# Score product with a contiguous moving operand and its sums in key order, accumulation by piece with the 512-column matmuls first, and GpSimd's Newton steps moved between pieces

## The chip, the cores and the metric

The kernel runs on 1 core of one Trainium2 chip. The metric is the device time of one execution in microseconds (us). PE is TensorE, DVE is VectorE, ACT is ScalarE, POOL is GpSimd and SP is SyncE.

## The reference

`x` is 4096 x 256 and `adj` 4096 x 4096, all in fp32. Two layers are computed, and each ends with a residual sum and a layer norm:

```python
def gnn0(x, adj, W, b):
    return relu((adj @ x) @ W.T + b)

def gnn1(x, adj, Wq, bq, Wk, bk, Wv, bv):
    q, k, v = x @ Wq.T + bq, x @ Wk.T + bk, x @ Wv.T + bv
    a = q @ k.T / sqrt(256) + adj + adj
    return softmax(a) @ v

x = layernorm(x + gnn0(x, adj, W, b))
x = layernorm(x + gnn1(x, adj, Wq, bq, Wk, bk, Wv, bv))
```

## The kernel before

**Split operands.** Every large product runs in the type fp32r on operands that are split into a high part (HI) and a low part (LO): ACT copies the value into HI, and DVE or POOL subtract HI from the value to get LO. A product of two split operands needs three matmuls (HI x HI, HI x LO, LO x HI). Where the moving operand has 256 columns, HI and LO of it stand side by side in `rhs_split`, so one matmul of 512 columns makes the first two products and one of 256 columns the third.

**Layer 1.** For each of 32 tiles of 128 rows, `aggregate` (L460) sums over 32 blocks of 128 columns of `adj`, in 4 chunks of 8 blocks. In a chunk the matmuls go by pairs of blocks: two of 512 columns (L473), then two of 256 (L476). DVE adds bias and residual and takes the statistics of the layer norm (`first_layer`, L839, `norm_stats`, L788). Its last step writes a first guess of 1/sqrt(variance), `ln_seed` (L802). POOL makes three Newton steps of four operations each from it (L1106 to L1114) and scales the rows (L1119).

**Between the layers** the rows are transposed and the projections made: `project_z` (L505, 512 columns of `x1T_split`, contiguous) and `project_v` (L521, 256 columns of `w_split`).

**Layer 2, attention.** For a tile `t` of 128 queries the 4096 keys are taken in 4 chunks of 1024 keys:

- `score` (L549) on PE: 2 PSUM banks of 512 keys, each with 6 matmuls of 512 columns. The moving operand is read from `x1T_split` in runs of 32 columns that lie 128 columns apart (L560), so that the sums stand in PSUM in the order in which they are needed later.
- `add_adj` (L931) on DVE: one operation over both banks, 1024 columns. It adds `adj`, writes `scores` and gives the maximum. It needs both banks (`s_product`). `whole_max` (L942) then gives the bias of the exponential (L951).
- `exp` (L742) on ACT, one operation for each chunk. The first chunk waits for the bias of the whole tile.
- `deal` (L358) on SP: four DMAs for each chunk carry the exponentials to other partitions (`dealt`, two buffers). SP waits for the exponential and for the transpose that frees the buffer.
- `transpose_p` (L953) on DVE: 32 x 32 blocks, into `pT`, of which there is one.
- ACT copies `pT` into HI, two pieces of 512 columns for each chunk (L753). POOL makes the LO part of the first piece (L1174, `pT_lo`), DVE that of the second (L806, its own `pT_lo`, L962).
- `attend` (L572) on PE: `chunk_ready` waits for both LO parts of a chunk; then for each of 8 blocks of 128 keys a matmul of 512 columns (L581) and one of 256 (L583), in turn.
- `residual` (L975) on DVE and the layer norm as above; POOL scales and stores (`finish`, L1162).

**Order.** The engines' programs are written out by hand and each runs strictly in its own order. On PE a step `t` is: score(t+1, 0), attend(t-1, 2), score(t+1, 1), attend(t-1, 3), score(t+1, 2), attend(t, 0), score(t+1, 3), attend(t, 1). On DVE (`step`, L995) it is: LO of (t-1, 3), add (t+1, 0), transpose (t, 0), LO (t, 0), add (t+1, 1), transpose (t, 1), residual and statistics of t-1, LO (t, 1), add (t+1, 2), transpose (t, 2), LO (t, 2), add (t+1, 3), `whole_max` of t+1, sums, transpose (t, 3). On POOL it is LO of chunks 0, 1 and 2 of t, then the whole layer norm of t-1 with its store, then LO of chunk 3 (L1192 to L1198). The DVE work in which tile t+1 gets its maximum thus stands between the transposes of tile t.

## Time and profile before

| | us |
|---|---|
| median of 3 runs (lowest to highest) | 1208.03 (1207.43 to 1208.35) |
| the profiled execution | 1209.78 |
| its span, first to last instruction | 1208.1 |
| PE busy | 1172.8 (97%) |
| PE weight loads busy | 999.5 (83%) |
| DVE busy | 810.7 (67%) |
| POOL busy | 600.5 (50%) |
| ACT busy | 496.5 (41%) |

Layer 1 runs until about 390 us, the projections until 448 us, attention from there to the end. The page's slices show PE busy at 9 tenths all along but for the first and the last, and the granted clock at 9 tenths or more but for the last. Matmuls are pipelined and the ends of their records are modelled, so "busy" on PE says little; how fast PE works is read from the distance between the starts of its records.

### The profile page before, as it was taken

Reading aid. Unit: us, or ns where it says so; the run is one execution under the profiler, and the core shown is the slowest. Engines: PE = TensorE matmul, PEld = TensorE weight load, DVE = VectorE, ACT = ScalarE, POOL = GpSimd, SP = SyncE. Lnnn points to the kernel's source line nnn. Section 1 sums busy time; section 2 is a strip of 40 time slices with the busy share of each in tenths; the row PEclk is TensorE's granted clock in tenths of the full one; section 3 lists DMA queues with packets and bytes.
Section 4 is the critical chain, followed back from the end, with each engine's and each line's share of the span. In section 5 each row is a group of like instructions: output and inputs, shape, how many; then the busy total and the mean of one; then the engine's idle time right before and its main releaser. Section 6 shows DMA issues by size and latency. Waiting matters only on the chain.

```text
span 1208.1 us, 22226 instructions
## 1 busy us (share of the span) xinstructions
PE 1172.8 (97%) x6266; PEld 999.5 (83%) x6266; DVE 810.7 (67%) x1384; ACT 496.5 (41%) x741; POOL 600.5 (50%) x1086
## 2 busy tenths in 40 slices
PE   7999999999999998999999999999999999999985
PEld 7888888888888876888888888888888888888864
DVE  6766556656655885767667767767767767767764
ACT  6533433433332762443443343343343343343341
POOL 0277777777778520343444444444444444443443
PEclk9999999999999999999999999999999999999997
DMA  8666676676664688799899899789898789888872
GB/s 263 217 218 222 231 226 216 222 234 213 223 231 150 174 236 213 199 215 208 189 210 213 192 216 206 200 219 205 201 214 217 194 213 211 200 211 210 205 168 50
DMA packets 153000, 249.33 MB, mean 206 GB/s; under 512 B 16560, under 2 KB 111536, under 8 KB 152976
## 3 DMA queue, kind: packets, MB, share of 16 engines
q1 hardware_dynamic: 148416, 236.58, 75.2%
q0 software_dynamic: 4560, 12.46, 3.2%
q8 instruction: 12, 0.20, 0.1%
q14 instruction: 12, 0.10, 0.0%
HBM read 160.89 MB, written 20.97 MB: 151 GB/s over the span
## 4 chain that ended last, share of the span: by engine, by line
PE 55%; DVE 1%; issue 1%; POOL 1%; DMA 0%; ACT 0%; SPq 0%; ACTq 0%; DVEq 0%; POOLq 0%
PE o_bank L581 18%; PE o_bank L583 9%; PE s_pair L410 9%; PE s_pair L412 9%; PE s_pair L411 9%; DVE pT_split L806 0%; DMA dealt<-scores 0%; POOL pT_split L1174 0%; PE t_bank L569 0%; ACT pT_split L753 0%; DVE pT L958 0%; DVE scores L936 0%; SPq L364 0%; POOL normed L1119 0%; DVE pT_last L958 0%
## 5 line engine op out<-in xcount | busy, mean ns | idle before, releaser
L581 PE MATMUL o_bank<-rhs_split,pT_split 128*128 128x512 f32 x1024 | 366.4, 396 | 10.7 <-DVE pT_split L806 6.4
L1174 POOL TENSOR_TENSOR pT_split<-pT,pT_split 128x512 fp32r<-128x512 f32 x126 | 163.2, 1295 | 375.9 <-ACT pT_split L753 375.1
L473 PE MATMUL o_bank<-rhs_split,a_split 128*128 128x512 f32 x1024 | 321.7, 395 | 0.0
L583 PE MATMUL o_bank<-rhs_split,pT_split 128*128 128x256 f32 x1024 | 288.4, 282 | 0.0
L753 ACT ACTIVATE pT_split<-pT 128x512 fp32r<-128x512 f32 x252 | 145.4, 624 | 328.0 <-DVE pT L958 323.7
L581 PEld LDWEIGHTS o_bank<-rhs_split,pT_split 128*128 128x128 f32 x1024 | 193.5, 189 | 58.8 <-POOL pT_split L1174 12.7
L476 PEld LDWEIGHTS o_bank<-rhs_split,a_split 128*128 128x128 f32 x1024 | 192.4, 188 | 45.5
L679 ACT ACTIVATE a_split<-a_raw 128x1024 fp32r<-128x1024 f32 x128 | 135.5, 1061 | 207.8 <-DMA a_raw<-in_adjT 161.9
L806 DVE TENSOR_TENSOR pT_split<-pT,pT_split 128x512 fp32r<-128x512 f32 x126 | 128.8, 1022 | 118.9 <-ACT pT_split L753 118.9
L410 PE MATMUL s_pair<-x1T_split,z_tile 128*128 128x512 f32 x512 | 206.8, 404 | 1.7 <-DVE row_max_of L936 1.0
L958 DVE STREAM_TRANSPOSE pT<-dealt 128x1024 f32<-128x1024 f32 x126 | 156.5, 1242 | 74.3 <-DMA dealt<-scores 69.4
L412 PE MATMUL s_pair<-x1T_split,z_tile 128*128 128x512 f32 x512 | 204.2, 399 | 0.0
L411 PE MATMUL s_pair<-x1T_split,z_tile 128*128 128x512 f32 x512 | 203.9, 398 | 0.0
L476 PE MATMUL o_bank<-rhs_split,a_split 128*128 128x256 f32 x1024 | 201.2, 278 | 0.0
L583 PEld LDWEIGHTS o_bank<-rhs_split,pT_split 128*128 128x128 f32 x1024 | 195.3, 191 | 5.0
L746 ACT ACTIVATE scores<-scores,exp_bias 128x1024 f32<-128x1024 f32 x128 | 145.8, 1141 | 110.4 <-DVE exp_bias L951 110.4
L936 DVE CUSTOM_DVE_ANT_0 scores<-s_pair,adj_ring 128x1024 f32<-128x1024 f32 x128 | 155.5, 1215 | 10.9 <-DMA adj_ring<-in_adj 7.7
L473 PEld LDWEIGHTS o_bank<-rhs_split,a_split 128*128 128x128 f32 x1024 | 155.9, 189 | 0.0
L806 DVE TENSOR_TENSOR a_split<-a_raw,a_split 128x1024 fp32r<-128x1024 f32 x128 | 148.5, 1220 | 1.5 <-ACT a_split L679 1.4
L410 PEld LDWEIGHTS s_pair<-x1T_split,z_tile 128*128 128x128 f32 x512 | 96.2, 188 | 24.7 <-DVE row_max_of L936 1.3
L412 PEld LDWEIGHTS s_pair<-x1T_split,z_tile 128*128 128x128 f32 x512 | 96.2, 188 | 24.6
L411 PEld LDWEIGHTS s_pair<-x1T_split,z_tile 128*128 128x128 f32 x512 | 96.5, 189 | 18.9
(111 smaller groups left out, 1081.2 us busy)
## 6 DMA issues: line engine op xcount, KB each, us to landing
a_raw<-in_adjT SPq DMA_DIRECT2D x128, 512.0 KB, 6.0
adj_ring<-in_adj SPq DMA_DIRECT2D x128, 512.0 KB, 5.3
dealt<-scores SPq DMA_DIRECT2D x512, 128.0 KB, 4.1
z_scratch<-z_stage SPq DMA_DIRECT2D x32, 256.0 KB, 3.2
z_tile<-z_scratch SPq DMA_DIRECT2D x32, 256.0 KB, 4.1
x_raw<-in_xT SPq DMA_DIRECT2D x8, 512.0 KB, 4.3
resid<-in_x SPq DMA_DIRECT2D x32, 128.0 KB, 2.3
x_scratch<-normed POOLq DMA_DIRECT2D x32, 128.0 KB, 2.3
```

The source lines that it names most:

```text
L410: pe.matmul(bank, left(HI), right(HI), start=first, stop=False)
L411: pe.matmul(bank, left(HI), right(LO), start=False, stop=False)
L412: return pe.matmul(bank, left(LO), right(HI), start=False, stop=last)
L473: pe.matmul(o_bank[slot][:, :], a_split[:, slot, c, HI, cols], rhs_split[:, jt, :, :], start=(jt == 0), stop=False)
L476: done = pe.matmul(o_bank[slot][:, D:2 * D], a_split[:, slot, c, LO, cols], rhs_split[:, jt, HI, :], start=False, stop=(jt == TILES - 1))
L581: pe.matmul(o_bank[slot][:, :], pT_split[:, piece % 4, HI, k, :], rhs_split[:, jt, :, :], start=(jt == 0), stop=False)
L583: done = pe.matmul(o_bank[slot][:, D:2 * D], pT_split[:, piece % 4, LO, k, :], rhs_split[:, jt, HI, :], start=False, stop=(jt == TILES - 1))
L746: act.activation(s, s, ACT.Exp, bias=exp_bias[:, slot, :], scale=2.0, accum_out=row_sum_of[:, slot, c:c + 1]).then_inc(p_ready, 1)
L806: return dve.tensor_tensor(out, whole, hi.bitcast(F32), ALU.subtract)
L936: dve.tensor_tensor_reduce(out=scores[:, slot, c * SCW:(c + 1) * SCW], in0=s_pair[c % 2].rearrange("p b n -> p (b n)"), in1=adj_ring[:, c ...
L958: dve.transpose(turned[:, :, :].rearrange("p w (q i) -> p q w i", q=QUADS), dealt[:, c % DR].rearrange("p q (w i) -> p q w i", i=S)).then_ ...
L1174: pool.tensor_tensor(pT_split[:, PP * c % 4, LO], turned[:, 0:GT], pT_split[:, PP * c % 4, HI].bitcast(F32), ALU.subtract).then_inc(pT_lo_ ...
```

## The change

1. `score` reads the 512 columns of a bank contiguously and writes them to PSUM in 16 runs of 32, 128 apart. A bank now holds the first or second half of the keys of a chunk (the host orders `adj` to suit), and each bank signals by itself.
2. `add_adj` is two operations of 512 columns for each chunk, one for each bank, each with its own wait, each writing 4 runs of 128 columns, and each with a maximum of its own. Waits that count these operations count twice as many.
3. `aggregate` issues the 8 matmuls of 512 columns of a chunk first, then the 8 of 256 columns.
4. `attend` goes by pieces: it waits for the HI part of a piece, issues 4 matmuls of 512 columns, waits for the piece's LO part (from POOL or from DVE), then issues 4 of 256 columns.
5. POOL makes the Newton steps of a tile in attention after LO of chunk 1, and only scales and stores after LO of chunk 2; LO of chunk 3 comes last, as before.

```diff
 def aggregate(t, slot, again, chunks=range(AC), first=False):
-    for j in range(0, JA, 2):
-        for part in (HI, LO):
-            for jj in (j, j + 1):
-                ...
+    for j in range(JA):
+        pe.matmul(o_bank[slot][:, :], a_split[:, slot, c, HI, j * P:(j + 1) * P],
+                  rhs_split[:, c * JA + j, :, :], start=(c == 0 and j == 0), stop=False)
+    for j in range(JA):
+        done = pe.matmul(o_bank[slot][:, D:2 * D], a_split[:, slot, c, LO, j * P:(j + 1) * P],
+                         rhs_split[:, c * JA + j, HI, :], start=False, ...)

 def score(i, slot, c):
-    need(pe, s_ready, SC * t + c - 1)
     for b in range(2):
+        need(pe, s_ready, SB * t + 2 * c + b - 3)
         for h in range(HALVES):
-            done = three_passes(s_bank[2 * (c % 2) + b],
+            done = three_passes(s_bank[2 * (c % 2) + b].rearrange("p (a w j) -> p w a j", a=QUADS, j=S),
                                 lambda part: z_tile[:, slot, part, h, :],
-                                lambda part: x1T_split[:, h, part, :].rearrange(
-                                    "p (c w a j) -> p c a w j", c=SC, w=WC, a=QUADS, j=S
-                                )[:, c, b * QUADS // 2:(b + 1) * QUADS // 2, :, :],
+                                lambda part: x1T_split[:, h, part, c * SCW + b * BANK:
+                                                       c * SCW + (b + 1) * BANK]
+                                .rearrange("p (w a j) -> p w a j", a=QUADS, j=S),
                                 h == 0, h == HALVES - 1)
-    done.then_inc(s_product, 1)
+        done.then_inc(s_product, 1)

 def attend(i, slot, c):
-    chunk_ready(pe, t, c)
     for piece in range(PP * c, PP * (c + 1)):
+        need(pe, pT_hi, HC * t + piece + 1)
         for k in range(GT):
             pe.matmul(o_bank[slot][:, :], pT_split[:, piece % 4, HI, k, :], ...)
+        need(pe, pT_lo_dve if piece % PP else pT_lo_pool, SC * t + c + 1)
+        for k in range(GT):
             done = pe.matmul(o_bank[slot][:, D:2 * D], pT_split[:, piece % 4, LO, k, :], ...)
         done.then_inc(pv_done, 1)

 def add_adj(i, slot, c):
-    hold(dve, "vector", s_product, SC * t + c + 1)
-    dve.tensor_tensor_reduce(out=scores[:, slot, c * SCW:(c + 1) * SCW],
-                             in0=s_pair[c % 2].rearrange("p b n -> p (b n)"), in1=adj_ring[:, c % AR, :], ...)
+    for b in range(2):
+        hold(dve, "vector", s_product, SB * t + 2 * c + b + 1)
+        dve.tensor_tensor_reduce(out=scores[:, slot, c * SCW:(c + 1) * SCW]
+                                 .rearrange("p (a n) -> p a n", a=QUADS)[:, :, b * P:(b + 1) * P],
+                                 in0=s_bank[2 * (c % 2) + b].rearrange("p (a n) -> p a n", a=QUADS),
+                                 in1=adj_ring[:, c % AR, b * BANK:(b + 1) * BANK]
+                                 .rearrange("p (a n) -> p a n", a=QUADS), ...)

 # GpSimd, a step of the attention loop
-    pieces(t)                 # pT_lo of chunks 0, 1, 2
-    finish(...)               # Newton steps, scaling, store
-    pT_lo(t, 3)
+    pT_lo(t, 0)
+    pT_lo(t, 1)
+    newton(TILES + 2 * i + slot, slot)
+    pT_lo(t, 2)
+    finish(i, slot, again)    # scaling, store
+    pT_lo(t, 3)
```

## Rows read from the trace of the kernel before

**Rows 1.** Who waited for whom: engine, operation, releaser: total us, times, longest.

```profile
PEld o_bank L581 <- POOL pT_split L1174: 12.7, 16, 4.6
...
PE o_bank L581 <- POOL pT_split L1174: 4.3, 1, 4.3
...
DVE scores L936 <- PE s_pair L412: 1.4, 3, 0.9
```

**Rows 2.** Timeline of PE, start of a step: start us, duration us, engine, line, operation.

```profile
498.64 0.48 PE L410 MATMUL s_pair<-x1T_split,z_tile 128*128 128x512 f32 x1
...
521.29 0.48 PE L410 MATMUL s_pair<-x1T_split,z_tile 128*128 128x512 f32 x1
...
1134.22 0.48 PE L410 MATMUL s_pair<-x1T_split,z_tile 128*128 128x512 f32 x1
```

**Rows 3.** Timeline of DVE: the bias of the exponential, tiles 3 and 30.

```profile
531.93 0.16 DVE L951 TENSOR_TENSOR exp_bias<-c_all,row_max 128x1 f32<-128x1 f32 x1
...
1148.04 0.16 DVE L951 TENSOR_TENSOR exp_bias<-c_all,row_max 128x1 f32<-128x1 f32 x1
```

**Rows 4.** Timeline of DVE, one period; in brackets idle time before, and releaser.

```profile
920.83 0.16 DVE L951 TENSOR_TENSOR exp_bias<-c_all,row_max 128x1 f32<-128x1 f32 x1
...
927.67 1.25 DVE L958 STREAM_TRANSPOSE pT<-dealt 128x1024 f32<-128x1024 f32 x1 [2.08 <-DMA dealt<-scores]
...
935.97 0.15 DVE L802 TENSOR_SCALAR guess<-half_bits 128x1 int32<-128x1 int32 x1
936.07 0.69 DVE L806 TENSOR_TENSOR pT_split<-pT,pT_split 128x512 fp32r<-128x512 f32 x1
936.68 1.22 DVE L936 CUSTOM_DVE_ANT_0 scores<-s_pair,adj_ring 128x1024 f32<-128x1024 f32 x1
...
937.82 1.24 DVE L958 STREAM_TRANSPOSE pT<-dealt 128x1024 f32<-128x1024 f32 x1
940.36 1.38 DVE L806 TENSOR_TENSOR pT_split<-pT,pT_split 128x512 fp32r<-128x512 f32 x1 [1.30 <-ACT pT_split L753]
...
943.40 0.16 DVE L951 TENSOR_TENSOR exp_bias<-c_all,row_max 128x1 f32<-128x1 f32 x1
```

**Rows 5.** Timeline of POOL over the same period.

```profile
918.58 0.64 POOL L1106 TENSOR_TENSOR newton_a<-guess 128x1 f32<-128x1 f32 x1
...
922.37 0.19 POOL L1114 TENSOR_TENSOR rstd<-rstd,newton_a 128x1 f32<-128x1 f32 x1
...
925.39 1.31 POOL L1174 TENSOR_TENSOR pT_split<-pT,pT_split 128x512 fp32r<-128x512 f32 x1
...
939.89 1.31 POOL L1174 TENSOR_TENSOR pT_split<-pT,pT_split 128x512 fp32r<-128x512 f32 x1 [3.90 <-ACT pT_split L753]
```

**Rows 6.** Timeline of PE in layer 1: pairs of 512 and of 256 columns.

```profile
302.05 0.63 PE L473 MATMUL o_bank<-rhs_split,a_split 128*128 128x512 f32 x2
302.51 0.40 PE L476 MATMUL o_bank<-rhs_split,a_split 128*128 128x256 f32 x2
302.74 0.63 PE L473 MATMUL o_bank<-rhs_split,a_split 128*128 128x512 f32 x2
```

**Rows 7.** Timeline of PE, project_v: eleven matmuls of 256 columns in a row.

```profile
398.95 0.28 PE L410 MATMUL s_pair<-w_split,x1T_split 128*128 128x256 f32 x1
...
400.15 0.28 PE L411 MATMUL s_pair<-w_split,x1T_split 128*128 128x256 f32 x1
```

**Rows 8.** Timeline of PE, score: eleven matmuls of a chunk.

```profile
901.25 0.40 PE L410 MATMUL s_pair<-x1T_split,z_tile 128*128 128x512 f32 x1
...
903.61 0.40 PE L411 MATMUL s_pair<-x1T_split,z_tile 128*128 128x512 f32 x1
```

**Rows 9.** Groups by line, busy us, mean ns: ACT from PSUM permuted, and in SBUF.

```profile
L711 ACT ACTIVATE z_raw<-s_pair,bz_col 128x512 f32<-128x512 f32 x14 | 16.6, 1184 | 16.0 <-PE s_pair L412 16.0
...
L753 ACT ACTIVATE pT_split<-pT 128x512 fp32r<-128x512 f32 x252 | 145.4, 624 | 328.0 <-DVE pT L958 323.7 <-PE o_bank L583 4.2
```

**Rows 10.** Timeline of PE: the first matmul of the last chunk of the last tile.

```profile
1192.52 0.47 PE L581 MATMUL o_bank<-rhs_split,pT_split 128*128 128x512 f32 x1 [0.73 <-DVE pT_split L806]
```

More of the change, by code:

```diff
@@ L47 @@
 AR = 2
+SB = 2 * SC
 AW = SCW // QUADS
@@ L347, in _ @@
             for c in range(AR, SC):
-                sp.wait_ge(s_ready, c - AR + 1)
+                sp.wait_ge(s_ready, 2 * (c - AR + 1))
                 load_adj(0, c)
@@ L352, in _ @@
             for c in range(AR):
-                sp.wait_ge(s_ready, SC + c - AR + 1)
+                sp.wait_ge(s_ready, 2 * (SC + c - AR + 1))
                 load_adj(1, c)
@@ L466, in aggregate @@
                     pe.wait_ge(a_ready, AC * t + c + 1)
-                    for j in range(0, JA, 2):
-                        for part in (HI, LO):
-                            for jj in (j, j + 1):
-                                jt = c * JA + jj
-                                cols = slice(jj * P, (jj + 1) * P)
-                                if part == HI:
-                                    pe.matmul(o_bank[slot][:, :], a_split[:, slot, c, HI, cols],
-                                              rhs_split[:, jt, :, :], start=(jt == 0), stop=False)
-                                else:
-                                    done = pe.matmul(o_bank[slot][:, D:2 * D], a_split[:, slot, c, LO, cols],
-                                                     rhs_split[:, jt, HI, :], start=False, stop=(jt == TILES - 1))
+                    for j in range(JA):
[3 more added lines that the diff above has]
+                        done = pe.matmul(o_bank[slot][:, D:2 * D], a_split[:, slot, c, LO, j * P:(j + 1) * P],
+                                         rhs_split[:, c * JA + j, HI, :], start=False,
+                                         stop=(c == AC - 1 and j == JA - 1))
                     done.then_inc(a_used, 1)
@@ L576, in attend @@
                     need(pe, o_read, t - 1)
-                chunk_ready(pe, t, c)
                 for piece in range(PP * c, PP * (c + 1)):
+                    need(pe, pT_hi, HC * t + piece + 1)
                     for k in range(GT):
-                        jt = piece * GT + k
-                        pe.matmul(o_bank[slot][:, :], pT_split[:, piece % 4, HI, k, :], rhs_split[:, jt, :, :],
-                                  start=(jt == 0), stop=False)
+                        pe.matmul(o_bank[slot][:, :], pT_split[:, piece % 4, HI, k, :],
+                                  rhs_split[:, piece * GT + k, :, :], start=(piece == 0 and k == 0), stop=False)
+                    need(pe, pT_lo_dve if piece % PP else pT_lo_pool, SC * t + c + 1)
+                    for k in range(GT):
                         done = pe.matmul(o_bank[slot][:, D:2 * D], pT_split[:, piece % 4, LO, k, :],
-                                         rhs_split[:, jt, HI, :], start=False, stop=(jt == TILES - 1))
+                                         rhs_split[:, piece * GT + k, HI, :], start=False,
+                                         stop=(piece == HC - 1 and k == GT - 1))
                     done.then_inc(pv_done, 1)
@@ L1097, in _, with newton @@
             pool.wait_ge(const_loaded, 80)
-            def normalise(n, slot):
+            def newton(n, slot):
                 hold(pool, "gpsimd", ln_seed, n + 1)
@@ L1126, in keep_x1 @@
                     pool.wait_ge(x1b_stored[slot], 16 * i)
-                normalise(t, slot)
+                newton(t, slot)
+                scale_rows(t, slot)
                 pool.wait_ge(ln_done, t + 1)
@@ L1175, in pT_lo, with turn @@
                                    pT_split[:, PP * c % 4, HI].bitcast(F32), ALU.subtract).then_inc(pT_lo_pool, 1)
-            def pieces(t):
-                for c in range(SC - 1):
-                    pT_lo(t, c)
-            pieces(0)
-            pT_lo(0, 3)
-            pieces(1)
-            finish(0, 0, False)
-            pT_lo(1, 3)
-            pieces(2)
-            finish(0, 1, False)
-            pT_lo(2, 3)
-            pieces(3)
-            finish(1, 0, True)
-            pT_lo(3, 3)
-            with pool.Fori(2, TILES // 2 - 1) as i:
-                pieces(2 * i)
-                finish(i - 1, 1, True)
-                pT_lo(2 * i, 3)
-                pieces(2 * i + 1)
-                finish(i, 0, True)
-                pT_lo(2 * i + 1, 3)
-            pieces(TILES - 2)
-            finish(TILES // 2 - 2, 1, True)
-            pT_lo(TILES - 2, 3)
+            def turn(t, i, slot, again):
+                pT_lo(t, 0)
[4 more added lines that the diff above has]
+                pT_lo(t, 3)
+            for c in range(SC):
+                pT_lo(0, c)
+            turn(1, 0, 0, False)
+            turn(2, 0, 1, False)
+            turn(3, 1, 0, True)
+            with pool.Fori(2, TILES // 2 - 1) as i:
+                turn(2 * i, i - 1, 1, True)
+                turn(2 * i + 1, i, 0, True)
+            turn(TILES - 2, TILES // 2 - 2, 1, True)
             for c in range(SC):
                 pT_lo(TILES - 1, c, pT_last[c % 2])
+            newton(2 * TILES - 2, 0)
             finish(TILES // 2 - 1, 0, True)
@@ L1219, in score_order, with bank_order @@
         return a.reshape(TILES, QUADS, S, -1).transpose(0, 2, 1, 3).reshape(a.shape)
+    def bank_order(a):
+        return a.reshape(-1, SC, QUADS, 2, WC // 2, S).transpose(0, 1, 3, 2, 4, 5).reshape(a.shape)
     x, adj = tile_order(x), tile_order(adj)
```

24 lines of the change are left out of this document (12 added, 12 removed).

## The prediction

> **What bounds the kernel now.** The page comes first: PE is busy 97% of the span and no other engine more than 67%, and the slices show PE at 9 tenths everywhere but at the two ends. That says that PE is the bound, or nearly. It doesn't say whether PE would finish earlier if it were given less to do, so three more views were read in this order: the waits, PE's own period in attention, and the period of DVE's work.
>
> The waits say who is ahead of whom. In the whole run PE's weight loads for the first matmul of a piece waited 16 times for POOL, 12.7 us, and the matmuls once more, 4.3 us. DVE's additions waited for PE 3 times, 1.4 us, out of 128 [rows 1]. So in attention PE waits now and then for the other engines, and they practically never for PE. That isn't how a kernel bound by PE looks.
>
> PE's period shows the same. Undisturbed, a step takes 22.65 us (498.64 to 521.29). From 498.64 to 1134.22 there are 28 steps in 635.58 us, 22.70 each [rows 2]. The bias of the exponential is written by DVE at 531.93 for tile 3 and at 1148.04 for tile 30: 27 periods in 616.11 us, **22.82 us each** [rows 3]. DVE begins ahead and loses 0.17 us a tile to PE, until its slack is used up and PE has to wait for it. What sets the end of attention is therefore not the matmuls but a loop beside them, which hardly contains PE:
>
> - bias written at 920.83; exponential on ACT, four DMAs issued by SP, data landed; DVE, idle for 2.08 us, starts the first transpose at 927.67: 6.84 us;
> - transposes, LO parts, additions and statistics on DVE in strict order to the next bias at 943.40: 15.73 us [rows 4].
>
> Sum 22.57 in this period; the mean over 27 is 22.82. An edit counts in attention by what it adds to or takes from this loop. A faster matmul counts there only if the loop falls below PE's 22.65 us.
>
> **The change part by part.**
>
> (a) *Additions by bank.* DVE's addition of 1024 columns starts at 936.68 and the next operation at 937.82: 1.14 us. The LO part of 512 columns starts at 936.07 and the next operation at 936.68: 0.61 us [rows 4]. Doubling the columns from 512 to 1024 adds 0.53, so 0.08 us of each operation doesn't depend on its size. Two additions of 512 take 1.22 us, 0.08 more than one of 1024. The second bank's wait comes behind the first on DVE, and queued behind it are a transpose or `whole_max`; but PE's sums are long there, as DVE hardly ever waits for them [rows 1]. Bounds: 0 (the fixed part is hidden) to 0.16 us (reading out the maximum isn't hidden). Of the four additions of a period three stand between the first transpose and the bias, so in the loop. The fourth lies ahead of the 2.08 us for which DVE waits for the DMA, and is covered. If that cover were gone it would cost 0.08 more.
>
> (b) *Newton steps between pieces.* The chain runs from 918.58 until 922.37 + 0.19 = 922.56; its first operation took 0.64 because DVE's LO part was running. From the end of the first operation (919.22) to the end of the chain are 3.34 us [rows 5]. In its new place it can start when the guess is ready, 935.97 + 0.15 = 936.12 [rows 4]. At that moment DVE runs LO of chunk 1 (936.07 to 936.76), so the first operation should end at about 936.8 and the chain at 936.8 + 3.34 = 940.15. POOL's LO part of chunk 2 is queued behind it. It started at 939.89 [rows 5] and now starts at about 940.15, **0.26 us later**. DVE waits for it: DVE's own LO part of chunk 2 starts at 940.36 and takes 1.38 us, where that of chunk 1 takes 0.69 with POOL idle [rows 4]. It ends 0.54 us behind POOL's. So the 0.26 us pass to DVE, and that is inside the loop.
>
> The Trainium skill (SBUF — State Buffer, section "SBUF: two separate sides") explains this pair: VectorE and GpSimd share one pair of ports, "an exclusive lock", which the one that starts first keeps for its whole instruction. By that rule the order of two starts 0.2 us apart decides over more than half a microsecond. This is the second rival below.
>
> The 0.08 of the addition ahead of this LO part disappears in the same wait. The loop gets 0.08 (addition 1) + 0.26 + 0.08 (addition 3) = **0.42 us a period**.
>
> What the move gives: POOL's LO part of chunk 3 stood behind the layer norm and started at 925.39 [rows 5]; it now starts some 2 us sooner, and this is where PE waited [rows 1]. But what is late next is the loop itself. The slack of a place within it isn't time. DVE's LO part of chunk 3 will now collide with POOL's and take 0.7 us longer, under the 2.08 us of DMA. The store that POOL issues moves with the layer norm, earlier than before against the same SP queue, and costs nothing.
>
> (c) *Contiguous moving operand, PSUM in runs.* A score matmul takes 2.36/10 = 0.236 us from start to start [rows 8]; a pair in layer 1 with contiguous operand takes 0.46/2 = 0.23 [rows 6]. So 0.006 us each may be won, 0.29 us for 48 matmuls. PE's period falls to 22.36. The loop doesn't notice: counted at nothing. The trace shows no matmul that writes PSUM in runs. The nearest row is ACT's: out of PSUM with permuted patterns 1184 ns for 512 columns, against 624 in plain order [rows 9]. That is 1.9 times; the lower bound is no cost.
>
> (d) *Order in layer 1.* Here PE is the bound. Two matmuls of 512 and two of 256 take 302.05 to 302.74, 0.46 + 0.23 us [rows 6], so 0.115 for one of 256. A long run of 256 takes 1.20/10 = 0.120 [rows 7]. A chunk now has 8 in a row: 0 to 8 x 0.005 = 0.04 us more, over 32 x 4 = 128 chunks **0 to 5.1 us; I take 2.5**, since the run of 8 lies between the two rows in length. In attention the runs of 4 cost up to 0.16 us of PE a tile, under the loop.
>
> (e) *Waits by piece.* A piece's first four matmuls need no LO part any more. In the loop's shadow this gives nothing. At the very end it does: the last chunk starts at 1192.52, released by DVE's LO part [rows 10], and 16 matmuls follow. After the change only the last four of 256 need it: 16 x 0.173 = 2.8 us become 0.46. **Gain 2.3 us.** PE's waits at the start of attention get shorter too, but DVE stands at its DMAs there, so nothing.
>
> (f) *Finer signals.* PE may start on a bank when that bank is read; it doesn't wait there now. SP's transfers wait for both additions of a chunk and keep their place.
>
> Sum: 2.5 + 27 x 0.42 = 11.3, - 2.3, together **+11.5 us**. The profiled execution (1209.78, span 1208.1 and 1.7 around it) would become 1221.3. The median of the runs is 1208.03, and 1219.5 with the same sum.
>
> **The rivals.**
>
> *Only the order of a lock is different, to the good.* If the Newton chain ends 0.3 us later than worked out, DVE starts its LO part of chunk 2 first (it wants to at 940.44), takes 0.69 instead of 1.38 and is no longer held. The loop then loses about 0.6 us and gains 0.16, falls to 22.4, and PE becomes the bound with 22.4 to 22.65. Attention gets 27 x 0.3 = 8 us shorter, the end 2.3, layer 1 2.5 longer: 1200. This is the faster side, and it decides from 0.3 us. For it: the margin is small. Against it: the chain's length repeats in the rows.
>
> *The loop has room.* The fixed part of an addition is hidden, or the chain is done before 939.9. Then the loop stays, and 2.5 - 2.3 are left: 1208, within 2.4 us of now.
>
> *The sums in runs cost PE.* If a score matmul takes more than 22.82 + 0.42 - 22.36 = 0.88 us / 48 = 0.018 us more than contiguous, PE is the bound and pays for the rest. With ACT's factor of 1.9, 48 x 0.21 = 10 us a tile, 320 in all: 1530. The Trainium skill (PSUM — Partial Sum Buffer, "Specifications (TRN2)") speaks for this rival: lines of 8 bytes, and any non-contiguous pattern slows matmuls significantly. By this rule the time would be the 1530. Against it stands only that runs of 32 fp32 values fill whole lines of 8 bytes.
>
> **How the numbers follow.** The loop takes more (1211 to 1224): 0.68. Lock to the good (1200): 0.17. Room in the loop (1208): 0.09. Runs in PSUM cost (1240 to 1530): 0.04. The rest, 0.02, slower for another reason. Bounds of the forecast: low 0 in layer 1, loop +0.16; high 5.1 and a loop of +0.5. The range is 1203 to 1225: it leaves out the long price of PSUM and the best of the lock case. A measurement tells 0.2% (2.4 us) from no change. Faster 0.17, same 0.09, slower 0.74.
>
> **What would show it.** Right: biases of the exponential 23.2 us apart; DVE's LO part of chunk 2 still at 1.3 us or more; additions of two times 0.61; score matmuls at 0.230 without gain; PE waiting for ACT or DVE in attention. Wrong: biases 22.7 us apart or less, that LO part at 0.69 us, score matmuls above 0.25.

## The result and the profile after

| | before | after |
|---|---|---|
| median (lowest to highest), 6 runs each | 1207.53 (1205.58 to 1208.35) | 1215.62 (1212.80 to 1218.86) |
| profiled execution, its span | 1209.78, 1208.1 | 1218.86, 1216.8 |

The ratio is **1.0068**, with a 95% interval of 1.0049 to 1.0088: the kernel is slower by 8.1 us (median against median), and the difference is larger than what can be told from no change. The profiled execution of after is the slowest of its six, so its own difference is 8.7 us of span. The granted clock was 1.00 from 450 to 1100 us in both profiled executions, so the clock isn't the cause. Line numbers of after are its own: score is at L411 to L413, the attention's products at L577 (512 columns) and L581 (256), the addition at L936, DVE's LO parts at L805, the bias at L953, POOL's LO parts at L1179 and its Newton steps at L1108 to L1116.

The first thing to look at is where the 8.7 us lie. Two rows of after's timeline of DVE, which answer to [rows 3], cut the run into three:

```profile
533.11 0.16 DVE L953 TENSOR_TENSOR exp_bias<-c_all,row_max 128x1 f32<-128x1 f32 x1
...
1157.70 0.16 DVE L953 TENSOR_TENSOR exp_bias<-c_all,row_max 128x1 f32<-128x1 f32 x1
```

| stretch | before | after | difference |
|---|---|---|---|
| start to the bias of tile 3 | 531.93 | 533.11 | +1.2 |
| bias of tile 3 to that of tile 30, 27 periods | 616.11 (22.82 each) | 624.59 (**23.13** each) | +8.5 |
| bias of tile 30 to the end of the span | 60.06 | 59.10 | -1.0 |

So the time was lost in the loop of attention. One period of after on DVE, of the kind of [rows 4]:

```profile
932.17 1.25 DVE L960 STREAM_TRANSPOSE pT<-dealt 128x1024 f32<-128x1024 f32 x1 [1.97 <-DMA dealt<-scores]
...
936.00 0.68 DVE L936 CUSTOM_DVE_ANT_0 scores<-s_pair,adj_ring 128x512 f32<-128x512 f32 x1
936.61 0.08 DVE L936 DVE_READ_ACCUMULATOR2_ANT row_max_of<- 128x1 f32 x1
936.61 0.68 DVE L936 CUSTOM_DVE_ANT_0 scores<-s_pair,adj_ring 128x512 f32<-128x512 f32 x1
...
940.55 0.15 DVE L801 TENSOR_SCALAR guess<-half_bits 128x1 int32<-128x1 int32 x1
940.65 0.69 DVE L805 TENSOR_TENSOR pT_split<-pT,pT_split 128x512 fp32r<-128x512 f32 x1
941.26 0.69 DVE L936 CUSTOM_DVE_ANT_0 scores<-s_pair,adj_ring 128x512 f32<-128x512 f32 x1
941.87 0.08 DVE L936 DVE_READ_ACCUMULATOR2_ANT row_max_of<- 128x1 f32 x1
941.87 0.69 DVE L936 CUSTOM_DVE_ANT_0 scores<-s_pair,adj_ring 128x512 f32<-128x512 f32 x1
942.48 0.08 DVE L936 DVE_READ_ACCUMULATOR2_ANT row_max_of<- 128x1 f32 x1
942.48 1.24 DVE L960 STREAM_TRANSPOSE pT<-dealt 128x1024 f32<-128x1024 f32 x1
945.01 1.50 DVE L805 TENSOR_TENSOR pT_split<-pT,pT_split 128x512 fp32r<-128x512 f32 x1 [1.30 <-ACT pT_split L752]
946.44 0.68 DVE L936 CUSTOM_DVE_ANT_0 scores<-s_pair,adj_ring 128x512 f32<-128x512 f32 x1
...
948.26 0.16 DVE L953 TENSOR_TENSOR exp_bias<-c_all,row_max 128x1 f32<-128x1 f32 x1
```

The two additions of a chunk start 0.61 apart and take 1.22 together (936.00 to 937.22) where one took 1.14. The LO part of chunk 2 takes 1.50 instead of 1.38. From the first transpose to the bias are 16.09 us in this period; it was 15.73. POOL in the same period, of the kind of [rows 5]:

```profile
940.88 0.51 POOL L1108 TENSOR_TENSOR newton_a<-guess 128x1 f32<-128x1 f32 x1 [0.32 <-DVE guess L801]
...
944.53 0.19 POOL L1116 TENSOR_TENSOR rstd<-rstd,newton_a 128x1 f32<-128x1 f32 x1
944.67 1.29 POOL L1179 TENSOR_TENSOR pT_split<-pT,pT_split 128x512 fp32r<-128x512 f32 x1
945.96 1.65 POOL L1123 TENSOR_SCALAR normed<-acc,mean_var,rstd 128x256 f32<-128x256 f32 x1
...
950.81 1.29 POOL L1179 TENSOR_TENSOR pT_split<-pT,pT_split 128x512 fp32r<-128x512 f32 x1 [1.83 <-ACT pT_split L752]
```

The chain of Newton steps now stands between two LO parts, those of chunks 1 and 2. The guess is ready at 940.55 + 0.15, the record of the chain's last operation ends at 944.72, and the LO part of chunk 2 starts at 944.67, 4.12 us after the guess began; before it was 3.92 us (935.97 to 939.89, [rows 4, 5]). DVE starts its own at 945.01, 0.34 us behind POOL, and is held. DVE's LO part of chunk 3, which ran alone before, now starts behind POOL's (950.81) and is held as well. From DVE in before, then in after:

```profile
923.75 0.69 DVE L806 TENSOR_TENSOR pT_split<-pT,pT_split 128x512 fp32r<-128x512 f32 x1 [1.30 <-ACT pT_split L753]
```

```profile
951.28 1.38 DVE L805 TENSOR_TENSOR pT_split<-pT,pT_split 128x512 fp32r<-128x512 f32 x1 [1.30 <-ACT pT_split L752]
...
954.97 1.25 DVE L960 STREAM_TRANSPOSE pT<-dealt 128x1024 f32<-128x1024 f32 x1 [1.10 <-DMA dealt<-scores]
```

This one costs nothing: DVE still waits 1.10 us for the DMA behind it.

TensorE shows the other side. Of the waits of after, of the kind of [rows 1] (total us, times, longest):

```profile
PEld o_bank L581 <- POOL pT_split L1179: 11.4, 23, 1.5
...
PE t_bank L566 <- ACT scores L745: 6.4, 19, 0.4
```

The second row is new. In the first steps after the start PE runs ahead at its own pace. Later it stops in `move_sums` (L566) and waits for the tile's last exponential, so for the bias of DVE's loop. Timeline of PE, first score product of tiles 3 and 30:

```profile
508.59 0.40 PE L411 MATMUL s_pair<-x1T_split,z_tile 128*128 128x512 f32 x1
...
1129.40 0.40 PE L411 MATMUL s_pair<-x1T_split,z_tile 128*128 128x512 f32 x1
```

27 steps in 620.81 us are 22.99 each, though an undisturbed one takes 22.41 (here in the first six steps from tile 3, and in every step of *max_first* below): PE got faster and is waiting.

### The profile page after: what moved, and what is told of

It reads as the page before. It is cut to its first block and busy times, and to the rows that moved or that the text cites. A ratio compares the mean times of both kernels' runs of the same rounds, so it can differ in the third digit from the quotient of the medians.

```text
span 1216.8 us, 22989 instructions
## 1 busy us (share of the span) xinstructions
PE 1173.6 (96%) x6266; PEld 1002.0 (82%) x6266; DVE 844.9 (69%) x1640; ACT 496.4 (41%) x741; POOL 605.3 (50%) x1086
## 5 line engine op out<-in xcount | busy, mean ns | idle before, releaser
L1179 POOL TENSOR_TENSOR pT_split<-pT,pT_split 128x512 fp32r<-128x512 f32 x126 | 162.6, 1291 | 371.2 <-ACT pT_split L752 371.2
L577 PE MATMUL o_bank<-rhs_split,pT_split 128*128 128x512 f32 x1024 | 279.0, 394 | 5.2 <-ACT pT_split L752 5.2
L469 PE MATMUL o_bank<-rhs_split,a_split 128*128 128x512 f32 x1024 | 256.6, 392 | 0.0
L805 DVE TENSOR_TENSOR pT_split<-pT,pT_split 128x512 fp32r<-128x512 f32 x126 | 153.6, 1219 | 118.9 <-ACT pT_split L752 118.9
L577 PEld LDWEIGHTS o_bank<-rhs_split,pT_split 128*128 128x128 f32 x1024 | 183.7, 189 | 38.0 <-ACT pT_split L752 5.9
L469 PEld LDWEIGHTS o_bank<-rhs_split,a_split 128*128 128x128 f32 x1024 | 184.2, 189 | 32.9
L411 PE MATMUL s_pair<-x1T_split,z_tile 128*128 128x512 f32 x512 | 203.0, 396 | 2.8 <-DVE row_max_of L936 2.5
L413 PE MATMUL s_pair<-x1T_split,z_tile 128*128 128x512 f32 x512 | 201.2, 393 | 0.0
L412 PE MATMUL s_pair<-x1T_split,z_tile 128*128 128x512 f32 x512 | 200.9, 392 | 0.0
L581 PEld LDWEIGHTS o_bank<-rhs_split,pT_split 128*128 128x128 f32 x1024 | 155.0, 189 | 32.4 <-POOL pT_split L1179 11.4
L936 DVE CUSTOM_DVE_ANT_0 scores<-s_pair,adj_ring 128x512 f32<-128x512 f32 x256 | 165.2, 680 | 9.4 <-PE s_pair L413 5.3
L581 PE MATMUL o_bank<-rhs_split,pT_split 128*128 128x256 f32 x1024 | 165.0, 283 | 4.3 <-POOL pT_split L1179 2.8
L805 DVE TENSOR_TENSOR a_split<-a_raw,a_split 128x1024 fp32r<-128x1024 f32 x128 | 148.5, 1221 | 1.1 <-ACT a_split L678 1.0
L472 PEld LDWEIGHTS o_bank<-rhs_split,a_split 128*128 128x128 f32 x1024 | 139.7, 190 | 10.0
L472 PE MATMUL o_bank<-rhs_split,a_split 128*128 128x256 f32 x1024 | 142.8, 282 | 0.0
L413 PEld LDWEIGHTS s_pair<-x1T_split,z_tile 128*128 128x128 f32 x512 | 96.0, 188 | 21.3
L411 PEld LDWEIGHTS s_pair<-x1T_split,z_tile 128*128 128x128 f32 x512 | 96.3, 188 | 20.7 <-DVE row_max_of L936 3.1
```

Source lines behind the costliest of these rows:

```text
L411: pe.matmul(bank, left(HI), right(HI), start=first, stop=False)
L412: pe.matmul(bank, left(HI), right(LO), start=False, stop=False)
L413: return pe.matmul(bank, left(LO), right(HI), start=False, stop=last)
L469: pe.matmul(o_bank[slot][:, :], a_split[:, slot, c, HI, j * P:(j + 1) * P], rhs_split[:, c * JA + j, :, :], start=(c == 0 and j == 0), sto ...
L472: done = pe.matmul(o_bank[slot][:, D:2 * D], a_split[:, slot, c, LO, j * P:(j + 1) * P], rhs_split[:, c * JA + j, HI, :], start=False, sto ...
L577: pe.matmul(o_bank[slot][:, :], pT_split[:, piece % 4, HI, k, :], rhs_split[:, piece * GT + k, :, :], start=(piece == 0 and k == 0), stop= ...
```

## The experiments

The theory was that of the prediction: in attention a chain from bias over exponential, DMA and DVE back to the bias sets the period, so each part of the change counts by what it adds to DVE's stretch between the first transpose and the bias. The main rival was that PE sets the period (it is busy 97% of the span) and its waits and orders cost. Each kernel is compared with runs of the kernel before on its own chip: their median was 1208.84 us for *max_first*, *before_max_first* and the two delays, 1205.75 for the four parts after them, and 1205.93 for the last four. So ratios are compared, not medians.

**Take work out of the loop.** DVE's LO part of chunk 2 goes behind the tile's maximum and bias, once in the changed kernel (*max_first*) and once in the kernel before (*before_max_first*); nothing else changes.

```diff
                 transpose_p(t, 2)
-                if not before_last:
-                    pT_lo(t, 2)
                 add_adj(*ahead, 3)
                 whole_max(t + 1, 1 - slot)
-                if before_last:
-                    pT_lo(t, 2)
+                pT_lo(t, 2)
```

> The changed kernel, with one edit on DVE: its LO part of chunk 2 is made after whole_max instead of before the last addition, as the step before the last already does. Theory (a loop of DVE, ACT, SP and DMA sets attention at 23.13 us a tile, PE alone needs 22.41): the loop loses the wait for ACT and the LO part, some 2.7 us, falls to about 20.4, and PE becomes the bound: bias to bias 22.4, additions again wait for PE's products, 28 steps take 627.5 us instead of 643, the run about 1200. Rival (PE sets the pace and its matmuls got slower by what else runs): no change, 1213 to 1218. Rival (the LO part now comes too late for PE): PE waits for DVE and the run is slower than 1216.

> The same edit on the kernel before. Theory: there PE alone needs 22.65 us a tile and the loop 22.82, so only the stalls can be won: 28 steps in 634.2 instead of 635.6, and something at the end where the loop leads: 1204 to 1207. If the loop isn't what sets the pace: no change within 0.2%.

*max_first*: 1196.18 us, ratio **0.9899** (0.9882 to 0.9915). *before_max_first*: 1205.63 us, 0.9976 (0.9966 to 0.9986). The timeline of DVE in *max_first*: the LO part stands behind the bias and takes 0.68, since POOL is done by then.

```profile
953.82 0.16 DVE L946 TENSOR_REDUCE chunk_max<-row_max_of 128x1 f32<-128x8 f32 x1
954.12 0.16 DVE L950 SCALAR_TENSOR_TENSOR row_max<-chunk_max,c_all 128x1 f32<-128x1 f32 x1
954.31 0.16 DVE L953 TENSOR_TENSOR exp_bias<-c_all,row_max 128x1 f32<-128x1 f32 x1
954.39 0.68 DVE L805 TENSOR_TENSOR pT_split<-pT,pT_split 128x512 fp32r<-128x512 f32 x1
```

And its timeline of PE, the first score product of tiles 3 and 30:

```profile
507.37 0.40 PE L411 MATMUL s_pair<-x1T_split,z_tile 128*128 128x512 f32 x1
...
1112.35 0.40 PE L411 MATMUL s_pair<-x1T_split,z_tile 128*128 128x512 f32 x1
```

27 steps in 604.98 us are 22.41 each, PE's own pace, in every step. And DVE's additions now wait for PE (total us, times, longest; in after it was 2 times, 5.3 us):

```profile
DVE scores L936 <- PE s_pair L413: 51.4, 58, 1.9
```

In *before_max_first* every step takes 22.65, and the biases of tiles 3 and 30 (530.52 and 1142.16) are 22.65 a tile apart too, instead of 22.82. So the move of one DVE instruction is worth 1.7% = 20 us in the changed kernel (1.0068 to 0.9899) and 2.9 us in the kernel before: what is gained ends where PE takes over, at 22.41 or at 22.65. This is the strongest evidence for the loop. With PE as the bound there would have been no gain.

**Put time into the loop, and beside it.** In the kernel before, DVE gets a reduction over 384 columns that nobody reads, once ahead of the maximum (*delay_loop*), once behind the bias (*delay_shadow*).

```diff
                 add_adj(*ahead, 3)
+                dve.tensor_reduce(spin[:, :], to_tile[:, :].unsqueeze(1).broadcast_to([P, 3, P]), AX_X, ALU.max)
                 whole_max(t + 1, 1 - slot)
```

> The kernel before, with one operation more on DVE in each step of attention, just ahead of whole_max: a maximum over 384 columns of a constant tile, about 0.45 us, whose result nobody reads. Theory (loop): 27 times 0.45 us, +12 us, 1219 to 1220, and bias to bias 23.2 to 23.3. Rival (PE is the bound, DVE busy 67%): below +1 us.

> The same operation just behind whole_max, in front of the sums. There DVE waits for the DMA later on for about 1 to 2 us. Theory (loop): the delay is covered, bias to bias stays at 22.8, less than +1.5 us. Rival (DVE's total work counts, or any delay counts): +12 us as in the other place.

*delay_loop*: 1212.77 us, 1.0037 (1.0025 to 1.0050). *delay_shadow*: 1207.30 us, 0.9992 (0.9983 to 1.0002). The same operation costs 4.5 us (0.37%) in one place and nothing in the other, so the place decides. But 4.5 is far below the 12 us that were expected. The timeline of DVE shows the first half of the reason:

```profile
921.00 0.08 DVE L938 DVE_READ_ACCUMULATOR2_ANT row_max_of<- 128x1 f32 x1
921.00 0.54 DVE L1018 TENSOR_REDUCE spin<-to_tile 128x3 f32<-128x384 f32 x1
921.46 0.14 DVE L946 TENSOR_REDUCE chunk_max<-row_max_of 128x1 f32<-128x4 f32 x1
```

The operation holds DVE for 0.46 us, but begins while the read-out of the maximum is still running; the stretch from first transpose to bias grows by only 0.31 (means over 27 tiles, table below), 8.4 us in all. The rest of the difference lies in the DMA part, from bias to first transpose, which was 0.21 shorter here than in before.

**One part of the change at a time.** *split_only* is before with the additions and the signals by bank. *newton_only* is before with the Newton steps in their new place. *newton_back* is the changed kernel with the Newton steps behind the LO part of chunk 2. *contig_split* is *split_only* with the contiguous score operand and the PSUM in key order.

```diff
-                hold(dve, "vector", s_product, SC * t + c + 1)
+                for b in range(2):
+                    hold(dve, "vector", s_product, SB * t + 2 * c + b + 1)
```

```diff
-                normalise(TILES + t, slot)
+                scale_rows(TILES + t, slot)
...
+                pT_lo(t, 1)
+                newton(TILES + 2 * i + slot, slot)
+                pT_lo(t, 2)
```

```diff
                 pT_lo(t, 1)
-                newton(TILES + 2 * i + slot, slot)
                 pT_lo(t, 2)
+                newton(TILES + 2 * i + slot, slot)
```

```diff
-                        done = three_passes(s_bank[2 * (c % 2) + b],
+                        done = three_passes(s_bank[2 * (c % 2) + b].rearrange("p (a w j) -> p w a j", a=QUADS, j=S),
```

The first diff is the core of *split_only*, the second that of *newton_only*, the third the whole of *newton_back*, the fourth a part of what *contig_split* has beyond *split_only* (it also has the contiguous operand, the additions' patterns and the order of `adj` of the changed kernel).

> The kernel before, with the additions split by bank alone (in the old order of columns, so that each half is contiguous), with waits by bank. Theory (loop): three more starts of 0.08 us in each period, bias to bias 23.05, +6.5 us, about 1214. Rival (finer waits help PE, the split costs nothing): 1206 to 1208.

> The kernel before, with the Newton steps between the pieces alone. The trace after shows POOL's LO part of chunk 2 only 0.13 us later and DVE's LO part 0.12 us longer. Theory (loop): bias to bias 22.95, +3.3 us, 1211; PE's waits for POOL vanish and give nothing. The prediction's own term was 0.26, +7 us. Rival (PE's wait for POOL set the pace): 1 to 2 us faster.

> The changed kernel with the Newton steps back behind LO of chunk 2. Theory (loop): the 0.12 us go, bias to bias 23.0, about 3 us faster than the changed kernel: 1212 to 1213. POOL's LO part of chunk 3 becomes late again, but PE no longer needs it at the start of the chunk.

> Parts 1 and 2 of the change alone: contiguous score operand, sums in key order, additions by bank; the orders of attend, aggregate and GpSimd as before. Theory (loop): the same time as the split alone, about 1214, though PE's own period falls from 22.65 to 22.4; score matmuls start 0.230 us apart. Rival (PE is the bound): 28 x 0.25 = 7 us faster than the split alone.

"Stretch" is the mean distance from a tile's first transpose to the next bias, "DMA part" the mean from that bias to the first transpose after it, both over 27 tiles; their sum is the period from tile 3 to tile 30.

| kernel | median us | ratio (95%) | stretch | DMA part | period |
|---|---|---|---|---|---|
| before | 1207.53 | | 15.73 | 7.09 | 22.82 |
| *delay_shadow* | 1207.30 | 0.9992 (0.9983 to 1.0002) | 15.73 | 7.01 | 22.74 |
| *delay_loop* | 1212.77 | 1.0037 (1.0025 to 1.0050) | 16.04 | 6.88 | 22.92 |
| *split_only* | 1210.24 | 1.0035 (1.0021 to 1.0049) | 15.94 | 6.93 | 22.88 |
| *newton_only* | 1212.10 | 1.0051 (1.0034 to 1.0068) | 15.91 | 7.00 | 22.92 |
| *contig_split* | 1209.92 | 1.0036 (1.0022 to 1.0050) | 15.95 | 6.86 | 22.81 |
| *newton_back* | 1208.93 | 1.0029 (1.0018 to 1.0040) | 15.95 | 6.85 | 22.80 |
| after | 1215.62 | 1.0068 (1.0049 to 1.0088) | 16.07 | 7.06 | 23.13 |
| *layer1_only* (below; attention as in before) | 1206.81 | 1.0009 (0.9998 to 1.0019) | 15.73 | 6.96 | 22.69 |

Three readings. The additions by bank lengthen the stretch by 0.21 and cost 0.35% = 4.2 us. The Newton steps lengthen it by 0.18 and cost 0.51% = 6.2 us alone; taking them back in the changed kernel shortens it by 0.12 and gives 1.0068 - 1.0029 = 0.39%, 4.7 us. The timeline of DVE in *newton_only* has the row that shows how, an LO part held for 1.56 us:

```profile
941.73 1.56 DVE L806 TENSOR_TENSOR pT_split<-pT,pT_split 128x512 fp32r<-128x512 f32 x1 [1.30 <-ACT pT_split L753]
```

The mean of this LO part, that of chunk 2, is 1.37 us in before, *split_only* and *newton_back*, 1.56 in *newton_only* and 1.49 in after. So the two parts don't quite add up: with the additions by bank DVE comes 0.06 us later to this LO part, while the Newton chain, which then decides when POOL starts, ends as long after the guess as before. And the contiguous operand with PSUM in key order changes nothing while the loop leads: 1.0036 against 1.0035.

What is **not settled** is the DMA part. It varies from 6.85 to 7.09 between kernels whose DMAs are the same, and by 0.13 (6.96 to 7.09) between before and *layer1_only*, whose attention is the same to the letter. All of it lies between the issue of the fourth DMA of the first chunk and its landing (means of 3.39 to 3.64 us over 27 tiles); the way from the bias to that issue takes 3.42 to 3.44 in every row of the table. So a period read from one execution is uncertain by some 0.1 us, 3 us of the run. The stretches, which repeat, and the ratios, which rest on several executions, carry the argument; the periods don't: *delay_loop* adds 0.31 to the stretch and 0.10 to the period of before's profile. Whether a longer stretch shortens the DMA part can't be told from one profiled execution of each kernel.

**The contiguous operand where PE leads.** *max_first_strided* is *max_first* with the score operand, the PSUM layout, the additions' patterns and the adjacency's order of before.

```diff
-                                            lambda part: x1T_split[:, h, part, c * SCW + b * BANK:
-                                                                   c * SCW + (b + 1) * BANK]
+                                            lambda part: x1T_split[:, h, part, :].rearrange(
+                                                "p (c w a j) -> p c a w j", c=SC, w=WC, a=QUADS, j=S
+                                            )[:, c, b * QUADS // 2:(b + 1) * QUADS // 2, :, :],
```

> max_first with the score operand, the PSUM layout, the additions' operands and the adjacency's order of before: what the contiguous operand is worth once TensorE bounds the loop. Theory that the operand is worth what the starts of the score products show (236 against 230 ns, 48 in a step, some 0.25 to 0.29 us of a step): period 22.65 to 22.70, hence 28 x 0.27 = 7.5 us more than max_first, ratio 0.996. Rival, that the 6 ns come from elsewhere (what else is at PSUM or SBUF at the time): period 22.41 and 0.990 as max_first.

1207.74 us, 1.0011 (1.0001 to 1.0022), against 0.9899 (0.9882 to 0.9915) with the contiguous operand. Timeline of PE, first score product of tiles 3 and 30:

```profile
507.43 0.40 PE L411 MATMUL s_pair<-x1T_split,z_tile 128*128 128x512 f32 x1
...
1122.49 0.40 PE L411 MATMUL s_pair<-x1T_split,z_tile 128*128 128x512 f32 x1
```

615.06 / 27 = **22.78 us**, in every step, not the expected 22.65 to 22.70. The contiguous operand, with PSUM in runs, is worth 22.78 - 22.41 = 0.37 us a step, 28 x 0.37 = 10.4 us; the two spans differ by 1204.7 - 1193.9 = 10.8. The score products give 0.28 of it: their starts are 238.1 ns apart with the strided operand and 232.3 with the contiguous one (means over these steps), 48 x 0.0058. The rest lies in other products: the attention's 512-column ones start 231.8 ns apart against 229.6, 32 x 0.0022 = 0.07 us a step, and its 256-column ones make up 0.02, though neither their operands nor their output changed. Why is open.

**The waits and the order by piece.** *pieces_only* is before with the products by piece alone.

```diff
-                chunk_ready(pe, t, c)
                 for piece in range(PP * c, PP * (c + 1)):
+                    need(pe, pT_hi, HC * t + piece + 1)
                     for k in range(GT):
                         ...
+                    need(pe, pT_lo_dve if piece % PP else pT_lo_pool, SC * t + c + 1)
+                    for k in range(GT):
```

> Before with one part of the change alone: the attention's products piece by piece, the 512-column ones first, the 256-column ones behind a wait of their own. Theory: in the loop nothing (period 22.75 to 22.82), at the end TensorE starts a piece without its LO and gains 2.3 to 2.5 us, less up to 1.5 us for VectorE's last Newton step behind GpSimd's: 0.8 to 2.5 us faster, ratio 0.998 to 0.9993. Rival, a wait more in each piece costs TensorE 4 x 28 times some tens of ns and lets the loop run later: slower by 2 us or more.

1206.62 us, 1.0002 (0.9992 to 1.0013). Timeline of PE, first score product of tiles 3 and 30, and a row of the waits:

```profile
508.03 0.40 PE L410 MATMUL s_pair<-x1T_split,z_tile 128*128 128x512 f32 x1
...
1123.09 0.40 PE L410 MATMUL s_pair<-x1T_split,z_tile 128*128 128x512 f32 x1
```

```profile
DVE scores L938 <- PE s_pair L412: 9.0, 27, 1.7
```

Again 615.06 / 27 = 22.78. The period is the number that the theory had, but for another reason: PE's own step has grown by 0.13 us, from 22.65, to what the loop takes anyway, and DVE now waits for PE in 27 cases (3 before, [rows 1]). The order 512 four times, 256 four times, with its waits by piece, costs PE 0.13 us a step: the 512-column products start 231.8 ns apart instead of 229.9, the 256-column ones 118.5 instead of 116.7. The loop had hidden it. The expected gain at the end didn't come, and that led to the last comparison.

**The end of the kernel.** Two rows are compared in all fourteen kernels: the last LO part of POOL and the last transfer that POOL issues (the result of tile 30). From before, timeline of POOL:

```profile
1190.53 1.30 POOL L1174 TENSOR_TENSOR pT_split<-pT_last,pT_split 128x512 fp32r<-128x512 f32 x1 [2.69 <-ACT pT_split L753]
...
1197.82 0.62 POOL L1168 DMA_DIRECT2D out<-normed  x1 [0.61 <-POOL normed L1119]
```

From after:

```profile
1199.26 1.29 POOL L1179 TENSOR_TENSOR pT_split<-pT_last,pT_split 128x512 fp32r<-128x512 f32 x1 [2.70 <-ACT pT_split L752]
1200.51 0.65 POOL L1108 TENSOR_TENSOR newton_a<-guess 128x1 f32<-128x1 f32 x1
...
1204.68 1.22 POOL L1123 TENSOR_SCALAR normed<-acc,mean_var,rstd 128x256 f32<-128x256 f32 x1 [0.21 <-issue]
1206.51 0.61 POOL L1173 DMA_DIRECT2D out<-normed  x1 [0.61 <-POOL normed L1123]
```

From POOL's last LO part to the end of the span (1208.12 and 1216.80, to two places): 17.59 before, 17.54 after. From POOL's last transfer: 10.30 and 10.29. In the twelve other kernels the two distances are 17.54 to 17.59 and 10.29 to 10.31. The start of the last attention product stands at 12.6 to 12.9 us before the end in the kernels with one wait for the chunk, at 14.3 to 14.4 in those with waits by piece: PE is done 1.5 us sooner, and the end doesn't notice. What the end follows is **POOL**: last LO part, twelve Newton operations for tile 30, the scaling, the transfer, and what comes behind it. That the end would come sooner if this work went elsewhere is not shown, as no run moved it.

The first reading had been another. In after, DVE's last Newton step waits for POOL's scaling, because both use the same small buffers, and it seemed that this wait gave the gain back. Timeline of DVE in after:

```profile
1205.14 0.15 DVE L801 TENSOR_SCALAR guess<-half_bits 128x1 int32<-128x1 int32 x1
1205.93 0.15 DVE L1082 TENSOR_SCALAR half_var<-var_eps 128x1 f32<-128x1 f32 x1 [0.64 <-POOL normed L1123]
```

*max_first_own* gives DVE buffers of its own, and a semaphore of its own for its last operation.

```diff
-                dve.scalar_tensor_tensor(out=newton_a[:, :], in0=r, scalar=half_var[:, :], in1=r,
+                dve.scalar_tensor_tensor(out=newton_b[:, :], in0=r, scalar=half_var[:, :], in1=r,
...
-                dve.scalar_tensor_tensor(out=rstd[:, :], in0=newton_a[:, :], scalar=1.5, in1=r,
+                dve.scalar_tensor_tensor(out=rstd_b[:, :], in0=newton_b[:, :], scalar=1.5, in1=r,
```

> The kernel max_first (the changed kernel with VectorE's LO of chunk 2 behind the tile's maximum) with buffers of their own for the Newton step of VectorE's last tile, so that it no longer waits for GpSimd's Newton step and scaling of tile 30. Theory that 1.5 us of what the waits by piece gained at the end were given back to that wait: the stretch from the last product's start to the end falls from some 14.3 us to 12.8, the period stays at TensorE's own 22.41, and the kernel is 1.5 us below max_first, some 0.9885 of before. Rival, that GpSimd's ports and not the shared buffers hold VectorE's last operations: no difference from max_first (0.990).

1196.34 us, 0.9915 (0.9897 to 0.9933), the same as *max_first* within the intervals. Timelines of DVE and of POOL at its end:

```profile
1183.22 0.15 DVE L1081 TENSOR_SCALAR half_var<-var_eps 128x1 f32<-128x1 f32 x1
...
1184.76 0.41 DVE L1092 TENSOR_SCALAR normed<-acc,mean_var,rstd_b 128x256 f32<-128x256 f32 x1
```

```profile
1184.39 0.61 POOL L1172 DMA_DIRECT2D out<-normed  x1 [0.61 <-POOL normed L1122]
```

DVE's wait is gone (1183.22 follows the guess at 1183.03 at once), and the span ends at 1194.7, 10.31 behind POOL's transfer as always. The expected 1.5 us didn't come. Neither of the two theories was right: what the rival expected (no difference) came, but not by its reason, the ports.

**The order in layer 1.** *layer1_only* is before with a chunk's eight 512-column products first, then its eight 256-column ones.

```diff
-                    for j in range(0, JA, 2):
-                        for part in (HI, LO):
-                            for jj in (j, j + 1):
                                 ...
+                    for j in range(JA):
+                        pe.matmul(o_bank[slot][:, :], a_split[:, slot, c, HI, j * P:(j + 1) * P],
                                   ...
+                    for j in range(JA):
+                        done = pe.matmul(o_bank[slot][:, D:2 * D], a_split[:, slot, c, LO, j * P:(j + 1) * P],
```

> Before with the order of layer 1's products alone: a chunk's 512-column products first, then its 256-column ones. The prediction's term: 2.5 us (0 to 5.1), ratio 1.002. What the changed kernel's trace shows instead: the span of layer 1's products grows by 0.8 us (357.5 to 358.4), 120 ns for 256 columns in a run where a pair gave 115, 231 ns for 512 columns where it gave 233; ratio 1.0007, not to be told from 1.

1206.81 us, 1.0009 (0.9998 to 1.0019). Timeline of PE in layer 1:

```profile
305.79 1.11 PE L471 MATMUL o_bank<-rhs_split,a_split 128*128 128x256 f32 x8
306.74 2.00 PE L468 MATMUL o_bank<-rhs_split,a_split 128*128 128x512 f32 x8
308.58 1.12 PE L471 MATMUL o_bank<-rhs_split,a_split 128*128 128x256 f32 x8
...
309.54 1.78 PE L468 MATMUL o_bank<-rhs_split,a_split 128*128 128x512 f32 x7
```

Eight products of 256 take 308.58 to 309.54 = 0.96 us, 0.120 each, as in [rows 7]. Eight of 512 take 1.84 us, 0.230 each. From the first to the last product of layer 1 are 358.36 us here and in after, 357.53 before: **+0.8 us**. The 512-column products take 3.1 us less in all and the 256-column ones 3.9 more (their distances from start to start summed: 238.9 to 235.8 and 118.7 to 122.6).

## Why the prediction came out as it did

The direction, the range and the place were right: 1215.62 lies between 1203 and 1225, and the loss is in the loop of DVE and DMA. The forecast of 1219.5 was 3.9 us too high. By its own steps:

- **The bound.** Right, and closer than it was put. *max_first*, *before_max_first* and the two delays show the loop. But the 22.82 us against PE's 22.65 came from one execution: in *layer1_only*, whose attention is that of before, the loop takes 22.69 and PE 22.65 in every step, and in *delay_shadow* it is 22.74 and again 22.65. Before stood at a near tie, with the loop ahead by 0.04 to 0.17 us; the change broke it.
- **(a) Additions by bank.** 0.08 + 0.08 = 0.16 us a period expected, the stretch grew by 0.21, which would be 27 x 0.21 = 5.7 us. That 27 x 0.16 = 4.3 meets the measured 4.2 is partly luck: the ratio's interval reaches from 2.5 to 5.9 us.
- **(b) Newton steps.** The mechanism was right, down to the first operation under DVE's LO part (it ended 0.84 us after the guess began, 0.83 expected). The term was 0.26: POOL's LO part is 0.20 later (4.12 against 3.92 us from the guess), as it starts 0.05 us before the end of the chain's last record. Alone the move adds 0.18 to the stretch, 6.2 us against 7.0; on top of the additions by bank it adds 0.12. DVE's LO part of chunk 3 was expected to collide with POOL's in turn, 0.7 us longer in the shadow of the DMA, and it did, from 0.69 to 1.38 us.
- **The sum in the loop.** 0.42 us expected, 0.34 in the stretch, 0.31 in the period: 8.5 us instead of 11.3. This is where the forecast was too high, though the 0.31 is itself uncertain by the spread of the DMA part.
- **(c) Contiguous operand.** Right that it gives nothing here, and that PSUM in runs costs nothing. The Trainium skill's PSUM page (PSUM — Partial Sum Buffer, "Specifications (TRN2)") says that any non-contiguous pattern slows matmuls significantly; here the measurement decides otherwise, with a median of 231 ns from start to start in runs of 32 values (*max_first*) against 236 before, and 230 in layer 1, whose operand is contiguous and whose PSUM isn't in runs. PE's period came to 22.41 instead of 22.36.
- **(d) Layer 1.** Mis-sized: 2.5 us taken, 0.8 measured. A product of 256 costs 0.120, as the row of the long run said, but I took a value between the rows and didn't see that products of 512 in a run get faster (230.2 ns from start to start against 233.3). The 3.1 us won there pay for most of the 3.9 lost on the 256-column ones.
- **(e) Waits by piece: the step that failed.** "Gain 2.3 us" took the last attention product as what sets the end. PE does finish 1.5 us sooner, but the end follows POOL's last LO part by 17.54 to 17.59 us in every kernel. *pieces_only* gained nothing. That the stretch behind the bias of tile 30 became 1.0 us shorter in after isn't this gain: until POOL's last LO part it was 41.56 us instead of 42.49, and this stretch varied from 41.6 to 43.2 in the runs.
- **(f) Finer signals.** Nothing, as expected.

With 0.8 for 2.5 and 0 for -2.3 the sum would be 0.8 + 11.3 = 12.1, further off than the forecast: two misses cancelled, and the loop's 2.8 us are what is left.

The rival of the lock order didn't come, but by a margin as small as worked out: POOL was ahead by 0.34 us. That it held DVE (0.69 against 1.50 us) agrees with the exclusive lock of the Trainium skill (SBUF — State Buffer, "SBUF: two separate sides"): the held part ends at 946.51, 0.55 us behind POOL's at 945.96. Its prize was real: *max_first*, which puts the LO part where POOL is done, is at 1196.2.

## What to carry to other kernels

When an engine is busy 97% and yet waits now and then, compare its undisturbed period with that of the chain beside it before costing an edit, and price each edit by the stretch of that chain on which it lies. Read such a period from more than one execution when the two lie within 1% of each other. A faster matmul operand that gives nothing may be worth ten microseconds (10.4 here) after one instruction has been moved off the chain, so the two belong in one trial. For the end of a kernel, look in several runs for the engine whose last instruction keeps a constant distance to the end; the engine that writes the last result needn't be it.

## What the runs showed of the hardware

- The end of the span came 10.29 to 10.31 us behind the last transfer issued by POOL, in kernels whose last transfer by SP was issued from 0.8 to 2.6 us after it.
- PSUM written in runs of 32 fp32 values cost a 512-column matmul nothing that shows: median 231 ns from start to start (224 to 236 for nine in ten), 236 with a strided moving operand and PSUM in order, 230 in layer 1 with a contiguous operand and PSUM not in runs. A price of the runs and a larger gain of the operand could cancel; no run has the contiguous operand with PSUM in order in `score`.
- The attention's products changed pace with the score products' operand: PE's own step was 22.65 (strided, pairs), 22.78 (strided, by piece), 22.56 (contiguous, pairs; the first steps of *contig_split*) and 22.41 (contiguous, by piece). The order by piece costs 0.13 with one operand and gains 0.15 with the other. In the attention's 512-column products the starts are 229.9, 231.8, 234.6 and 229.6 ns apart in these four cases (means of undisturbed steps). Why is open.
